# Unread products on TensorE in every Householder step, and the row's sum of squares ahead of Q's update

### Which function is being tuned?

```python
def reference(x, adj, ...):
    # layer 0: two graph convolutions, then an LSTM over windows of p = 1..4 nodes
    h = relu(einsum('ts,bsh->bth', adj, x @ Wg0 + bg0))
    h = relu(einsum('ts,bsh->bth', adj, h @ Wg1 + bg1))
    for p in range(1, 5):
        h[:, p-1::p] = lstm_last(Wih[p-1], Whh[p-1], bih[p-1], bhh[p-1], windows(h, p))
    x = layernorm(x + h)
    # layer 1: spectral
    deg = sum(adj, 0) + sum(adj, 1) - diagonal(adj)
    L_norm = rsqrt(deg)[:, None] * (diag(deg) - adj) * rsqrt(deg)[None, :]
    _, U = eigh(L_norm)
    h = relu(einsum('mn,bnd->bmd', U.T, x) @ W1 + b1) @ W2 + b2
    x = layernorm(x + einsum('nm,bmd->bnd', U, h))
    # layers 2 and 3: a split graph convolution and causal attention, each with a layernorm
    ...
```

### Which lines change?

TensorE gets products of the identity with itself into bank 2, which nobody reads: 6, 1 and 2 of them in the setup, and 7, 6 or 5 in each Householder step (fewer where a convolution or a weight has its turn). VectorE, in rows under 64 long, forms the sum of squares directly behind the new row, and updates Q after it; before, Q's update stood between them.

```diff
--- before.py
+++ after.py
@@ -460,17 +460,26 @@
 
         @block.tensor
         def _(pe):
+            def keep_clock(times, spare=1):
+
+                for _ in range(times):
+                    pe.matmul(bank[spare][:, 0:N], ident[:, :], ident[:, :], start=True, stop=True)
+
+
             pe.wait_ge(const_ready, 6)
             pe.wait_ge(ld_adj, 16)
             pe.transpose(bank[0][:, 0:N], adj_sb[:, :], ident[:, :]).then_inc(e_ten, 1)
+            keep_clock(6, 2)
             pe.wait_ge(e_vec, 9)
             pe.matmul(bank[1][:, 0:N], ones[:, :], deg_row[:, :], start=True, stop=True).then_inc(e_ten, 1)
+            keep_clock(1, 2)
             pe.wait_ge(e_vec, 11)
             pe.transpose(bank[0][:, 0:N], lap[:, :], ident[:, :]).then_inc(e_ten, 1)
             pe.matmul(bank[6][0:1, 0:N], ones[:, 0:1], adjT[:, :], start=True, stop=True).then_inc(rows_done, 1)
             pe.wait_ge(e_vec, 14)
             pe.matmul(bank[7][:, 0:N], BQ[:, 0, 0:1].broadcast_to([N, N]), ident[:, :], start=True, stop=True)\
                 .then_inc(e_ten, 1)
+            keep_clock(2, 2)
             pe.wait_ge(rows_read, 1)
 
             def convolutions():
@@ -544,17 +553,20 @@
                         .then_inc(setup_done, 1)
 
 
-            conv = convolutions()
+            conv, END = convolutions(), object()
             for k in range(NSTEP):
                 q = k + 1
                 z = 2 if k % RESCALE == RESCALE - 1 else 1
                 pe.wait_ge(w_ready, k + 1)
                 pe.matmul(bank_y[k % 2][:, q:N], prod[:, z:z + 1].broadcast_to([N, N]), BQ[:, 0, q:N], start=True, stop=True)\
                     .then_inc(y_done, 1)
-                if k >= FILL_FROM:
-                    next(conv, None)
+                spare_products = 7 if k < 50 else 6 if k < 85 else 5
+                if k >= FILL_FROM and next(conv, END) is not END:
+                    spare_products -= 1
                 if k + 1 in weight_at:
                     weights(weight_at[k + 1])
+                    spare_products -= 2
+                keep_clock(spare_products, 2)
             pe.wait_ge(B_updated, NSTEP)
             pe.wait_ge(q_final, 1)
             pe.matmul(bank[4][:, 0:1], BQ[:, 0, N - 1:N].broadcast_to([N, N]), BQ[:, 1, N - 1:N], start=True, stop=True)
@@ -601,12 +613,6 @@
                     pe.matmul(o, HS[L][:, b, :], ident[:, :], start=True, stop=False)
                     mm = pe.matmul(o, ident[:, :], xs[L][:, b, :], start=False, stop=True)
                 mm.then_inc(pB["back"], 1)
-
-            def keep_clock(times, spare=1):
-
-                for _ in range(times):
-                    pe.matmul(bank[spare][:, 0:N], ident[:, :], ident[:, :], start=True, stop=True)
-
 
             pe.wait_ge(vec_ready, 1)
             pe.transpose(bank[3][:, 0:N], zt[:, :], ident[:, :]).then_inc(e_ten, 1)
@@ -823,13 +829,12 @@
                 gamma = gam_rep[:, k:k + 1]
                 beta = beta_big if rescale else inv_gam[:, k + 1:k + 2]
                 z = 2 if rescale else 1
-                if k > 0:
-                    at_Q = update_Q(before, k - 1)
                 if q >= SUMS_ON_VECTOR:
                     v.wait_ge(x_ready, k + 1)
                     v.scalar_tensor_tensor(AU[:, q:N], x_q, 4.0, x_q, ALU.mult, ALU.mult, accum_out=sumsq4[:, :])\
                         .then_inc(sumsq_done, 1)
                 if k > 0:
+                    at_Q = update_Q(before, k - 1)
                     update_B(before, k - 1)
                     v.wait_ge(hh_own, at_Q)
                 else:
```

### Where does the old version spend its time?

One profiled execution on the slowest core, in us unless ns is written; L12 is line 12 of the kernel. 1 busy time (PEld: TensorE's weight loads), 2 busy tenths in 40 slices (PEclk: granted clock), 3 DMA queues, 4 the chain that ended last, 5 costly groups with the idle time before them and its releaser, 6 DMA issues.

```text
span 460.1 us, 6422 instructions; the slowest of 8 cores (454.6 to 460.1 us)
## 1 busy us (share of the span) xinstructions
PE 245.0 (53%) x940; PEld 192.9 (42%) x940; DVE 422.3 (92%) x3337; ACT 162.0 (35%) x739; POOL 89.5 (19%) x169
## 2 busy tenths in 40 slices
PE   3355555555544444343323333767967661089994
PEld 1243344444433333232222222356867561069893
DVE  5999999999999999999999999999799999983776
ACT  2344344344444433432323232535243330015242
POOL 5222222222222222232322222000000000010312
PEclk9999999999999999999999999978788776558886
DMA  6500000000000000000000000000000000000001
GB/s 147 163 2 0 1 2 1 1 1 1 1 1 1 1 1 1 1 1 1 2 1 1 1 1 1 0 1 1 1 0 2 0 1 0 1 1 1 0 1 46
DMA packets 5150, 4.48 MB, mean 10 GB/s; under 512 B 466, under 2 KB 4084, under 8 KB 5108
## 3 DMA queue, kind: packets, MB, share of 16 engines
q1 hardware_dynamic: 5108, 4.08, 3.4%
HBM read 3.56 MB, written 0.52 MB: 9 GB/s over the span
## 4 chain that ended last, share of the span: by engine, by line
DVE 70%; PE 17%; POOL 5%; ACT 4%; issue 3%; DVEq 0%; POOLq 0%; ACTq 0%
DVE xrow L878 6%; DVE hc L854 6%; DVE junk_v L871 6%; POOL norm L443 5%; DVE hc L869 4%; DVE BQ L809 4%; DVE BQ L813 4%; PE bank L585 3%; DVE hc L863 3%; DVE zt L837 3%; ACT junk_a L299 3%; DVE terms L1058 2%; DVE dxs L844 2%; DVE upd L875 2%; DVE cmpb L1081 2%
## 5 line engine op out<-in xcount | busy, mean ns | idle before, releaser
L552 PE MATMUL bank<-BQ,prod 128*128 128x127 f32 (+62 forms) x252 | 86.9, 442 | 154.4 <-DVE zt L837 154.4
L552 PEld LDWEIGHTS bank<-BQ,prod 128*128 128x128 f32 x252 | 63.1, 311 | 182.7 <-DVE zt L837 181.6
L443 POOL TENSOR_TENSOR norm<-sumsq,half_col 128x1 f32<-128x1 f32 x126 | 72.6, 576 | 206.7 <-ACT junk_a L299 112.2
L301 ACT ACTIVATE junk_t<-xrow 128x126 f32<-128x126 f32 (+62 forms) x126 | 31.4, 249 | 78.9 <-DVE xrow L878 78.8
L585 PE MATMUL bank<-hid,WihT 128*128 128x128 f32 (+3 forms) x144 | 43.8, 467 | 9.9 <-DVE hid L954 8.9
L299 ACT ACTIVATE junk_a<-xrow 128x127 f32<-128x127 f32 (+62 forms) x63 | 17.9, 285 | 80.8 <-DVE xrow L878 79.7
L585 PEld LDWEIGHTS bank<-hid,WihT 128*128 128x128 f32 x144 | 32.5, 246 | 18.4 <-DVE hid L954 10.3
L335 ACT ACTIVATE gates<-bank,b_col 128x128 f32<-128x128 f32 (+3 forms) x72 | 27.5, 427 | 28.6 <-PE bank L592 22.4
L813 DVE SCALAR_TENSOR_TENSOR BQ<-xrow,upd,BQ 128x127 f32<-128x127 f32 (+62 forms) x126 | 35.4, 281 | 0.0
L878 DVE SCALAR_TENSOR_TENSOR xrow<-xrow,hc,bank 128x127 f32<-128x127 f32 (+62 forms) x126 | 35.3, 280 | 0.0
L809 DVE SCALAR_TENSOR_TENSOR BQ<-xrow,upd,BQ 128x127 f32<-128x127 f32 (+62 forms) x126 | 35.3, 280 | 0.0
(11 more groups left out here) (393 smaller groups left out, 693.0 us busy)
## 6 DMA issues: line engine op xcount, KB each, us to landing
xs<-in_x SPq DMA_DIRECT2D x2, 256.0 KB, 4.5
out<-wnat SPq DMA_DIRECT2D x4, 128.0 KB, 1.9
W_sb<-in_L_gnn_W SPq DMA_DIRECT2D x1, 192.0 KB, 3.2
Wqkv_sb<-in_L_gnn_Wqkv SPq DMA_DIRECT2D x1, 192.0 KB, 3.4
Wg_sb<-in_L_gnn_Wg SPq DMA_DIRECT2D x2, 64.0 KB
W_sb<-in_L_gnn_W SPq DMA_DIRECT2D x2, 64.0 KB, 2.4
adj_sb<-in_adj SPq DMA_DIRECT2D x1, 64.0 KB, 1.9
Wo_sb<-in_L_gnn_Wo SPq DMA_DIRECT2D x1, 64.0 KB, 2.9
```

The lines of the kernel that those rows point to most:

```text
L301: act.activation(junk_t[:, q + 1:N], xrow[k % 2][:, q + 1:N], ACT.Square, accum_out=tail[:, :])
L443: pool.tensor_tensor(norm2[:, :], sumsq4[:, :], half_col[:, :], ALU.pow).then_inc(norm_done, 1)
L552: pe.matmul(bank_y[k % 2][:, q:N], prod[:, z:z + 1].broadcast_to([N, N]), BQ[:, 0, q:N], start=True, stop=True)\
```

### How long did it take before?

| | |
|---|---|
| time, median of 3 runs | 462.88 us (461.88 to 464.06) |
| profiled execution | 462.11 us, span 460.1 us |
| busy share of the span | VectorE 92%, TensorE 53%, ScalarE 35%, GpSimd 19% |
| VectorE busy, 200 to 250 us | 49.47 of 50 us |
| chain that ended last, whole span | VectorE 70%, TensorE 17%, GpSimd 5%, ScalarE 4% |
| idle time of VectorE ahead of L854, the reader of the norm | 5.8 us in 126 steps |
| longest TensorE piece of the chain behind the loop | L585, 20 instructions, 7.35 us from 302.69 us |
| clock column of TensorE | 1.00 up to 300 us, 0.50 in 304 to 308 us, 0.81 in 424 to 440 us |

### What was expected?

The prediction took VectorE, busy over 95% of it, to bound the Householder loop. It summed 462.9 + 3.5 (order) + 0.5 (products) - 1 (LSTM) to about 466 us, 8 times in 10 between 458.5 and 473.

### What happened to the run time?

Change in run time: +1.4%.

The changed kernel takes 469.35 us (median of 4 runs, 468.72 to 470.03) against 462.44 us for the kernel before in the same comparison: 1.0144 times as long, 95% interval 1.0117 to 1.0172.

The account below looks back on a forecast made before the run.

Parts of the forecast that it names:

- the netting: Short-row Householder steps: zt about 0.10 us later, less what norm wins back; net +0.02 to +0.10, say +0.055 us a step.
- the earlier norm: Short-row steps: with the sum of squares directly behind the new row, norm was to come 0.07 us earlier.
- the step on which the prediction leant: Householder step read before the change: norm ends at 202.44, its reader starts at 202.55, hardly any wait to win back.
- a cost of 0 to 1 us in the loop: Householder loop: seven unread products, 2.0 us, with y just fit a step of 2.2 to 2.45 us.
- a gain of 1 us in the LSTM stages: Behind the loop: first LSTM products start fast, but VectorE is full there too, so only about 1 us gained.
- the faster pace: TensorE, kept busy by unread products, was to go over to 0.14 us an instruction from about 0.21 to 0.26.
- the pace of 0.14 us: TensorE in the loop: time per unread instruction, read from twenty in 2.85 us; made 14 instructions 2.0 us.
- the piece of 7.35 us: LSTM products standing in one piece of the chain, at half clock in the kernel before.
- the prediction's best case: LSTM products at full clock because TensorE never cooled, and norm binding more short steps than read: 457 us.

### Why was the prediction right in direction and short in size?

**Main cause.** In the 63 steps on rows of 64 values and fewer, the sum of squares now stands directly behind the new row that it reads. It cannot start before that row is written, while Q's update, which stood there, could; all that follows comes 0.12 us later, and the step gets 0.09 us longer. The new order alone made the kernel 1.0137 times as long (1.0077 to 1.0197) and the last 62 of these steps took 133.9 us instead of 128.4. The unread products alone made no difference (0.9985, 0.9952 to 1.0018). Of the 7.2 us between the two profiled spans, 5.6 us are lost in the 63 steps, 0.8 us are won ahead of them and 2.4 us are lost behind the loop.

**The place of the loss was right, its size was not.** The prediction said that without Q's update in between the sum must wait for the row, that zt and all behind it come 0.10 us later, and that little is won back at the norm; it took a net of 0.055 us a step, 3.5 us. Measured: zt (the product with Q) 0.13 us later in both halves of the short rows, the norm's reader 0.08 to 0.09 us later, the step 0.09 us longer, 5.6 us together. The mis-sized term is the netting. The prediction let the earlier norm take back up to 0.08 of 0.10 us. But that reader also waits for half_turned, a small result of VectorE itself, and starts at least 0.26 us behind the start of the instruction that makes it. In the kernel before it started 0.30 to 0.32 us behind it on average, after 0.27: the norm had been holding it back by 0.03 to 0.04 us only, and that is all that came back. In the step on which the prediction leant, the reader starts 0.27 us behind half_turned (kernel before):

```profile
202.28 0.15 DVE L846 SCALAR_TENSOR_TENSOR hc<-hc,xrow 128x1 f32<-128x1 f32 x1
...
202.55 0.22 DVE L854 SCALAR_TENSOR_TENSOR hc<-norm,hc,sumsq 128x1 f32<-128x1 f32 x1
```

There the norm held nothing back, and the full cost should have been charged. It is a step of the kind that comes every fourth time, in which half_turned and not the norm set the reader's start already before: these steps got 0.12 us longer, the other three of four 0.08 us.

**The wait belongs to a reader directly behind its writer, and not to the sum of squares alone.** With B's update put between the row and the sum, and Q's update directly ahead of the product that reads Q, the sum started as in the kernel before (0.36 and 0.30 us behind the row), but zt started 0.12 us later than before and the steps were as long as with the change (133.8 us for the last 62; the kernel 1.0110 times as long, 1.0063 to 1.0158). The Trainium skill, "VectorE: DVE Perf Modes", section "The DRAIN you can't avoid", states that a semaphore after each of eight copies cost nothing against one after the last. In this kernel, with instructions of 0.2 to 0.3 us, the measurement decides otherwise for a dependent pair: the sum starts 0.29 us behind the row that it reads, an independent update 0.17 us behind it, some 0.12 us of difference per pair. Each reader here also waits on a semaphore of its writer, and no run tells the share of the semaphore from that of the data.

**A free instruction gave nothing back.** With the new order kept and a short reciprocal, which stood just ahead of the norm's reader, moved into the wait behind the row, the loop stayed as long (last new row at 293.3 us against 293.4). The reciprocal fitted into the wait, but it had cost nothing in its old place either: it lay in the wait of the norm's reader for half_turned.

**The unread products: the sign was wrong.** The prediction put down a cost of 0 to 1 us in the loop, 0.5 in its sum, and a gain of 1 us in the LSTM stages. It was right that TensorE would work at the faster pace (eight instructions in 1.06 us, where four took that before) and that seven products fit into a step (14 instructions took 1.73 us in the first, not 2.0; the pace of 0.14 us had been read where the granted clock was 0.81). But they cost nothing there. They gained: 0.4 us ahead of the first new row on the slowest core of the first trace (0 to 0.8 us by core), where VectorE in the kernel before waits on three products of TensorE (0.43, 0.38 and 0.41 us), and 0.3 to 0.4 us over the steps on long rows. Behind the loop the run with products alone took 172.1 us on its slowest core against 172.3: the gain of 1 us did not come. The first LSTM products did start fast (12 instructions in 5.42 us on all eight cores, 6.9 to 8.1 us before), but the next ones wait for VectorE's hidden state, and they started 14.85 to 14.87 us behind the last new row on every core with and without the unread products. So TensorE stood idle for 7.4 us; its granted clock fell to 0.50 meanwhile (a mean of 0.54 in 296 to 304 us on the slowest core), and the piece of 7.35 us, which the prediction's best case wanted at full clock, took 7.19 us (6.4 to 7.7 us by core, 6.6 to 7.7 before). That best case also wanted a norm that binds more of the short steps; it bound them by the 0.03 to 0.04 us above.

**Behind the loop**, the 2.4 us lost were not forecast. In the first trace of the change TensorE's clock, wherever it was up behind 318 us, stood at 0.81 on every core; in the kernel before it stood at 1.00 there, and 0.81 appears on two cores only, from 423 us on. Of the 2.5 us that the slowest core took longer behind its last new row, 1.2 us come in the LSTM stages and 1.3 us between 122 and 136 us behind that row, around 424 us, where the kernel before still has 1.00 for 5 us. That the clock made them is argued from these places, not shown. When the change was run again on another chip, all cores had 1.00 in 424 to 448 us, and it was 1.0095 times as long (1.0063 to 1.0127), which is what the loop alone makes (5.6 us lost, less than 1 us gained, of 458.5 us). What decides which execution gets 0.81 was not settled: with the products alone half of the cores had it, with the new order alone two cores, and whether both together bring it on on the first chip stays open.

**How near the forecast came, and by what luck.** The loop was forecast 4.0 us longer (3.5 for the order, 0.5 for the products) and became 4.8 us longer. That is near because two misses partly cancel: the order cost 2.1 us more than forecast and the products 1.3 us less. The rest of the difference lies behind the loop, where a gain of 1 us was forecast and the first pair of traces shows a loss of 2.4 us.

### What carries over to other kernels?

Where an engine takes its next instruction before the last has ended, as VectorE does here, an independent instruction between a result and its reader is nearly free, and what its removal costs shows in no list of waits: compare start to start, not idle time. Before moving an instruction to fill a wait, check that its old place was not itself in the shadow of another result. Before counting on an earlier input, list every result that the reader waits for and find the one that comes second, in every kind of step and not in one alone.

### What did the runs show of the hardware?

- VectorE, rows of 44 values: an independent instruction starts 0.17 us behind the start of one that lasts 0.26 us; one that reads its result and waits on its semaphore 0.29 us behind it, 0.03 us behind its end. With rows of 33 values and fewer the two distances are 0.15 and 0.27 us on average.
